# Four-layer sequence kernel: the last sequence's second and third adapter layer in tiles of 128 tokens, roles read one by one, and a new order of steps

**Profile.** The page is one execution under the profiler, slowest core; times in us unless marked ns, Lnnn a source line. Parts: engine busy times, 40 slices in busy tenths (PEclk is TensorE's granted clock), DMA queues, the critical chain, the costliest instruction groups (busy, mean ns, idle before and its releaser), DMA issues.

```text
span 185.3 us, 3099 instructions
## 1 busy us (share of the span) xinstructions
PE 177.8 (96%) x1085; PEld 157.1 (85%) x1085; DVE 102.3 (55%) x255; ACT 99.3 (54%) x200; POOL 51.7 (28%) x67
## 2 busy tenths in 40 slices
PE   5899999999999999999999999999999999999972
PEld 4679999998888888888888889888999999999651
DVE  1249779855666476445212377344751035656794
ACT  3156979497947667375134265336347164375240
POOL 2221075978403898000020000301020002103541
PEclk9999999999999999999999999999999999999998
DMA  5599321257306279200000000000000000000033
GB/s 170 132 302 346 100 79 76 78 154 176 107 8 214 65 158 283 74 0 0 0 0 0 0 4 0 2 0 0 7 0 4 0 0 4 0 0 0 4 111 115
DMA packets 7823, 12.84 MB, mean 69 GB/s; under 512 B 1136, under 2 KB 2176, under 8 KB 7808
## 3 DMA queue, kind: packets, MB, share of 16 engines
q1 hardware_dynamic: 7664, 12.38, 22.2%
q10 hardware_dynamic: 144, 0.26, 0.4%
HBM read 11.59 MB, written 1.05 MB: 68 GB/s over the span
## 4 chain that ended last, share of the span: by engine, by line
PE 87%; DVE 5%; SPq 3%; issue 1%; DMA 1%; ACT 1%; DVEq 0%; ACTq 0%
PE ring L1134 52%; PE acc L1362 12%; PE acc L1385 11%; PE ring L1224 2%; PE ring L1173 2%; PE ring L1229 2%; SPq L657 2%; PE ring L1256 2%; PE ring L1239 2%; DVE res L1099 1%; DVE bn L943 1%; DMA gb<-in_expert_rows 1%; DVE res L1118 1%; PE acc L1347 1%; PE ring L1243 1%
## 5 line engine op out<-in xcount | busy, mean ns | idle before, releaser
L1134 PE MATMUL ring<-attn,w 128*128 128x512 f32 (+1 forms) x240 | 48.4, 348 | 0.0
L746 ACT ACTIVATE hidden<-ring,sv 128x512 fp32r<-128x512 f32 (+1 forms) x40 | 24.2, 606 | 44.8 <-PE ring L1134 24.6
L1026 DVE TENSOR_TENSOR hidden<-ring,hidden 128x512 fp32r<-128x512 f32 (+1 forms) x40 | 23.2, 583 | 43.5 <-ACT ring L747 43.4
L1134 PEld LDWEIGHTS ring<-attn,w 128*128 128x128 f32 x240 | 38.9, 189 | 5.5
L706 POOL TENSOR_TENSOR w<-raw,w 128x512 fp32r<-128x512 f32 x17 | 21.8, 1285 | 28.7 <-DVE w L908 24.6
L720 POOL TENSOR_TENSOR rstd<-veps,mhalf 128x2 f32<-128x2 f32 x12 | 8.3, 692 | 71.2 <-DVE veps L949 71.1
L1134 PE MATMUL ring<-cms,w 128*128 128x256 f32 (+1 forms) x144 | 24.8, 319 | 0.0
L1362 PE MATMUL acc<-hidden,w 128*128 128x512 f32 x96 | 24.4, 394 | 0.0
L1385 PE MATMUL acc<-hidden,w 128*128 128x256 f32 (+1 forms) x132 | 23.3, 322 | 0.0
L747 ACT ACTIVATE ring<-ring,sv 128x512 f32<-128x512 f32 (+1 forms) x40 | 22.9, 573 | 0.0
L1134 PEld LDWEIGHTS ring<-cms,w 128*128 128x128 f32 x144 | 21.1, 190 | 2.0 <-DVE cms L1037 0.2
(11 more groups left out here) (124 smaller groups left out, 257.6 us busy)
## 6 DMA issues: line engine op xcount, KB each, us to landing
raw<-in_weights SPq DMA_DIRECT2D x24, 256.0 KB, 2.9
raw<-in_adapters SPq DMA_DIRECT2D x8, 256.0 KB, 3.5
raw<-in_adapters SPq DMA_DIRECT2D x4, 261.5 KB, 3.7
gb<-in_expert_rows SPq DMA_DIRECT2D x4, 256.0 KB, 6.1
out_x<-res SPq DMA_DIRECT2D x8, 128.0 KB, 1.8
res<-in_xs SPq DMA_DIRECT2D x3, 256.0 KB, 4.1
res<-in_xs ACTq DMA_DIRECT2D x1, 256.0 KB, 3.4
gb<-in_expert_rows SPq DMA_DIRECT2D x4, 4.0 KB
```

What stands on the lines that cost most here:

```text
L746: a.activation(hi, src, ACT.Gelu, bias=bias).then_inc(done, 1)
L1026: v.tensor_tensor(hidden[:, m % HID_SLOTS, LO, 0:w], ring[bank_of[("H1" if phase == 0 else "H2A", i, 0)]][:, 0:w], hidden[:, m % HID_SLOTS ...
L1134: ins = t.matmul(out, l, r, start=(start and n == 0), stop=(stop and n == len(todo) - 1))
```

**Old kernel.**

| | before |
|---|---|
| time, median of 3 runs | 187.55 us (187.2 to 187.57) |
| profiled execution: its time, its span | 187.1 us, 185.3 us |
| TensorE matmul busy | 177.8 us, 96% of the span |
| VectorE, ScalarE, GpSimd busy | 102.3, 99.3, 51.7 us |
| granted TensorE clock, mean | 0.997 of full |
| chain that ended last, by engine | TensorE 87%, VectorE 5%, SyncE's queue 3%, DMA 1%, ScalarE 1% |
| DMA | 12.84 MB, mean 69 GB/s |

**Task.**

```python
def adapter(role, x, Wd, bd, Wu, bu, gamma, beta):      # layers 0, 2 and 3, each with its own weights
    h = gelu(x @ Wd[role] + bd[role])                   # 256 -> 128
    y = x + h @ Wu[role] + bu[role]                     # 128 -> 256
    return layernorm(y) * gamma[role] + beta[role]

def middle(x, codes):                                   # layer 1
    attn = softmax((x @ Wq) @ (x @ Wk).T * V ** -0.5) @ (x @ Wv) @ Wp + bp
    cms = gelu(attn @ cW1 + cb1) @ cW2 + cb2 + one_hot(codes)      # 256 -> 1024 -> 256
    mod = gelu(concat(attn, cms) @ mW1 + mb1) @ mW2 + mb2          # 512 -> 1024 -> 256
    return clip(x + cms + mod, 0, 1)

x = adapter(role, x, ...)    # L0
x = middle(x, codes)         # L1
x = adapter(role, x, ...)    # L2
x = adapter(role, x, ...)    # L3
```

**Modification.** The order of steps is new throughout. For sequence 3, layers 2 and 3 are done per tile of 128 tokens with new step kinds (ZT, RT, DT, UT, NT, TT, FT, GT; the second digit is the tile), in plain fp32. SyncE reads the role of sequence 0 alone ahead of its first load and the four roles together only when a later adapter needs them; ScalarE's queue issues mn.2, x.0, and, after a role read of its own, the adapter of sequence 1. The engines that split weights and add biases are assigned anew. The closing WARM.7 is gone, and the opening warm-up products are 12 instead of 14.

```diff
--- before.py
+++ after.py
@@ -49,32 +49,33 @@
 SCHEDULE = """
-mn.0 WARM.13 WARM.1 BC.0 mn.1 RB.00 D.00 adp.00 adp.01 RB.01 x.1 BC.1 U.00 D.01 N.00 mn.3 mn.2 U.01 MN.0 T.00
...
-D.32 F.30 MOD.25 Z.30 Z.31 END.0 END.1 adp.23 U.32 D.23 U.23 F.32 G.30 D.31 N.23 U.31 T.23 F.31 RB.33 G.32
-D.33 G.31 U.33 F.33 G.33 WARM.7
+RB.00 mn.2 WARM.12 BC.0 D.00 mn.1 BC.1 adp.00 x.1 D.01 mn.0 RB.01 U.00 mn.3 N.00 U.01 adp.02 MN.0 T.00 x.2
+D.02 BC.2 N.01 MN.1 RB.02 w.0 Y.0 T.01 U.02 S.0 N.02 Y.1 E.0 V.0 S.1 T.02 V.1 PT.0 E.1 x.3 adp.01 w.1 Y.2 A.0
+PT.1 BC.3 S.2 adp.03 A.1 w.4 RB.03 w.2 w.6 w.5 V.2 D.03 H1.00 w.8 E.2 CB.0 w.16 H1.01 H1.02 w.3 H1.03 H1.04
+w.7 H1.05 CMS.00 w.10 adp.21 U.03 adp.22 CMS.01 CMS.02 N.03 PT.2 CMS.03 CMS.04 H1.06 w.11 w.9 w.12 H1.07
+CMS.05 CE.0 T.03 H2A.02 CMS.06 CMS.07 H2A.01 x.0 H2A.04 H2A.00 Y.3 H2B.00 w.13 H2B.01 H2B.02 w.15 H2A.03
+adp.20 S.3 H2B.03 MOD.00 MOD.01 w.14 w.18 E.3 A.2 H2B.04 H2A.06 w.17 H2A.07 H2A.05 PT.3 MOD.02 MOD.03 H2B.05
+V.3 H2B.06 H2B.07 MOD.04 A.3 MOD.05 Z.11 Z.10 Z.00 MOD.06 MOD.07 H1.10 Z.01 H1.11 ZC.1 RB.21 w.19 H2A.12 H1.12
+D.20 adp.30 CMS.10 H1.13 CMS.11 RB.20 D.21 H1.14 H1.15 U.20 U.21 N.20 adp.31 CMS.12 N.21 CMS.13 CMS.14 H1.16
+H1.17 H2A.14 T.20 CMS.15 CMS.16 CMS.17 H2A.11 H2A.13 H2A.10 H2A.20 CE.1 H2B.10 H2B.11 RB.31 adp.32 H2B.12
+H2B.13 MOD.10 H2A.15 H2B.14 MOD.11 H2A.17 H2B.15 MOD.12 MOD.13 T.21 MOD.14 RB.30 H2A.16 H2A.25 MOD.15 H2B.16
+H2A.22 H2B.17 RB.22 H2B.20 H2A.21 Z.20 H2A.23 MOD.16 Z.21 MOD.17 H2B.21 H2B.22 H2A.24 adp.23 adp.33 H2B.23
+MOD.20 D.22 D.30 U.22 U.30 RT.20 H2A.27 F.30 MOD.21 N.22 H2B.24 MOD.22 H2B.25 H2A.26 T.22 H2B.26 H2B.27 MOD.23
+RT.21 MOD.24 G.30 MOD.25 Z.30 RB.32 D.32 ZT.0 ZT.1 END.0 END.1 U.32 DT.20 DT.21 UT.20 UT.21 D.31 F.32 NT.20
+NT.21 G.32 U.31 TT.20 TT.21 F.31 RT.30 G.31 DT.30 RT.31 DT.31 UT.30 UT.31 FT.30 FT.31 GT.30 GT.31
 """
...
 SPLITS = """
-AP mn.1 w.6 x.0 x.3 w.1 w.2 w.11 adp.23
-AV adp.00 mn.2 adp.02 x.2 adp.21 w.9 adp.22 adp.31 adp.33
-PV adp.01 x.1 mn.3 w.15
-VP w.4 w.16 w.19 adp.32
-VV mn.0 w.3 w.13
+AP mn.3 w.1 adp.03 w.4 w.3 w.7 w.9 w.12 x.0 w.18 adp.30
+AV adp.01 w.6 adp.21 w.13
+PV mn.2 mn.1 adp.20
+VP adp.00 x.3 w.5 w.8 w.16 w.10 adp.22 w.15
+VV mn.0 adp.32
 """
...
 BIAS_ON = """
-A RB.01 RB.02 RB.31 RB.32 RB.33
-V RB.00 RB.20 RB.30
+A RB.00 RB.32 RT.30 RT.31
+V RB.21
...
 ROWS_ON = """
-VV N.00 N.01 N.02 N.03 N.20 N.21 N.22 N.23
+A NT.20 NT.21
+VV N.00 N.01 N.02 N.03 N.21 N.22
 """
...
+TURN_ON = """
+AA TT.20
+VA TT.21
+"""
...
-EARLY = "x.0"
+TURN_ON = """
...
+        def tile_in(l, kf, tt):
+
+            return (res[:, L] if l == 2 else last_in(L))[:, kf, tile(tt)]
+
+        def tile_bias(l, kf, tt):
+
+            return (yn[:, RT_AT] if l == 2 else res[:, L])[:, kf, tile(tt)]
+
+        def tile_bias_ready(eng, i):
+            l, tt = i
+            eng.wait_ge(dve["BC"], nth("BC", L))
+            if l == 2:
+                eng.wait_ge(*clipped(L, 0, "clip"))
+                eng.wait_ge(dve["ZT"], nth("ZT", tt))
+                eng.wait_ge(pe["T"], n_rows - 1)
+            else:
+                for kf in range(KF):
+                    eng.wait_ge(*half_turned(tt, kf))
+
...
+            role = {}
+
+            def know(b):
+
+                if b in role:
+                    return
+                if not role:
+                    role[b] = sp.value_load(roles[0:1, b:b + 1], min_val=0, max_val=E - 1)
+                    return
+                _, regs = nc.values_load_multi_w_load_instructions(roles[0:1, 0:B], engines=SP_ONLY, min_val=0,
+                                                                   max_val=E - 1)
+                role.update(zip(range(B), regs))
...
                     l, b = i
+                    know(b)
...
             mine = [p for p in PIECES if p not in early]
+            know(next(i[1] for kind, i in mine if kind == "adp"))
             for piece in mine:
-                if piece[0] == "adp" and not role:
-                    _, role = nc.values_load_multi_w_load_instructions(roles[0:1, 0:B], engines=SP_ONLY, min_val=0,
-                                                                       max_val=E - 1)
...
+                if kind == "GT":
+                    sp.wait_ge(dve["GT"], nth(kind, i))
+                    sp.dma_start(out[L, i[1] * P:(i[1] + 1) * P, :], yn[:, NT_AT, i[1], :]).then_inc(s_out, 16)
...
+                elif kind == "UT":
+                    l, tt = i
+                    pool.wait_ge(dve["UT"], nth("UT", i))
+                    pool.tensor_tensor(rstd[:, li[l], L, tt:tt + 1], veps[:, li[l], L, tt:tt + 1], mhalf[:, 0:1], ALU.pow)\
+                        .then_inc(pool_rstd_t, 1)
...
+                elif piece[0] == "adp":
+                    b = piece[1][1]
+                    mine = a.value_load(roles[0:1, b:b + 1], min_val=0, max_val=E - 1)
+                    a.dma_start(raw[:, place_of[piece][1], :], adapters0[bass.ds(mine, 1), :, :]
+                                .rearrange("o p n -> p (o n)")).then_inc(landed(piece)[0], 16)
+                    a.dma_start(landed_rows(b), expert_rows[bass.ds(mine, 1), 0:ROWS4 * V]
+                                .rearrange("o (l n) -> (o l) n", l=ROWS4)).then_inc(s_rows[b], 16)
+                    continue
...
+                elif kind == "DT":
+                    l, tt = i
+                    a.wait_ge(pe["DT"], nth("DT", i))
+                    a.activation(act_t[:, l - 2, tt, :], ring[bank_of[(kind, i, 0)]][:, 0:P], ACT.Gelu,
+                                 bias=ev(L, BD[l])).then_inc(act["DT"], 1)
...
+                elif kind == "NT" and tile_rows_on(i[1]) == "A":
+                    tt = i[1]
+                    a.wait_ge(dve["NT_nmr"], n_tile["A"][tt])
+                    a.wait_ge(pe["T"], n_rows)
+                    a.activation(yn[:, NT_AT, tt, :], ring[bank_of[("UT", i, 0)]][:, 0:V], ACT.Identity,
+                                 scale=rstd[:, li[2], L, tt:tt + 1], bias=nmr[:, li[2], L, tt:tt + 1])\
+                        .then_inc(act["NT"], 1)
...
+                elif kind == "ZT":
+                    z = res[:, L, KF - 1, tile(i)]
+                    v.wait_ge(pe["end"], KF)
+                    v.wait_ge(dve["CE_res"], res_count[chunk_of_group[LAST]])
+                    step(v.tensor_tensor(z, sums_of(L, KF - 1)[:, tile(i)], z, ALU.add))
+                    v.tensor_scalar(z, z, 0.0, 1.0, ALU.max, ALU.min).then_inc(dve["ZT"], 1)
...
+                elif kind == "UT":
+                    l, tt = i
+                    v.wait_ge(pe["UT"], nth("UT", i))
+                    step(v.bn_stats(bn[:, L, tt, :], ring[bank_of[(kind, i, 0)]][:, 0:V]))
+                    step(v.bn_aggr(mv[:, li[l], L, tt, :], bn[:, L, tt, :]))
+                    v.tensor_scalar(veps[:, li[l], L, tt:tt + 1], mv[:, li[l], L, tt, 1:2], LN_EPS, None, ALU.add)\
+                        .then_inc(dve["UT"], 1)
+                elif kind == "NT":
+                    n, tt = li[2], i[1]
+                    v.wait_ge(pool_rstd_t, nth("UT", i))
+                    if tile_rows_on(tt) == "A":
+                        v.scalar_tensor_tensor(out=nmr[:, n, L, tt:tt + 1], in0=mv[:, n, L, tt, 0:1], scalar=-1.0,
+                                               in1=rstd[:, n, L, tt:tt + 1], op0=ALU.mult, op1=ALU.mult)\
+                            .then_inc(dve["NT_nmr"], 1)
+                    else:
+                        v.wait_ge(pe["T"], n_rows)
+                        v.tensor_scalar(yn[:, NT_AT, tt, :], ring[bank_of[("UT", i, 0)]][:, 0:V], mv[:, n, L, tt, 0:1],
+                                        rstd[:, n, L, tt:tt + 1], ALU.subtract, ALU.mult).then_inc(dve["NT"], 1)
...
+                elif kind == "FT":
+                    n, tt = li[3], i[1]
+                    v.wait_ge(s_gb[L], 16)
+                    v.scalar_tensor_tensor(out=yn[:, NT_AT, tt, :], in0=ring[bank_of[("UT", i, 0)]][:, 0:V],
+                                           scalar=mv[:, n, L, tt, 0:1], in1=gb[:, L, 0, :], op0=ALU.subtract,
+                                           op1=ALU.mult).then_inc(dve["FT"], 1)
+                elif kind == "GT":
+                    n, tt = li[3], i[1]
+                    v.wait_ge(pool_rstd_t, nth("UT", i))
+                    v.wait_ge(dve["FT"], nth("FT", i))
+                    v.scalar_tensor_tensor(out=yn[:, NT_AT, tt, :], in0=yn[:, NT_AT, tt, :],
+                                           scalar=rstd[:, n, L, tt:tt + 1], in1=gb[:, L, 1, :],
+                                           op0=ALU.mult, op1=ALU.add).then_inc(dve["GT"], 1)
...
+                elif kind == "DT":
+                    l, tt = i
+                    t.wait_ge(*landed(("adp", (l, L))))
+                    for kf in range(KF):
+                        if l == 3:
+                            t.wait_ge(*half_turned(tt, kf))
+                        elif kf == 0:
+                            t.wait_ge(*clipped(L, 0, "clip"))
+                        else:
```

(79 more changed lines are left out.)

80 lines of the change are left out of this document (62 added, 18 removed).

**Predicted.** TensorE was taken to bound the middle, so only the two ends could shrink: 187.55 us less 1.5 us (opening) and 2.4 us (end) gave 183.65 us. Predicted 183.7 us, range 182.0 to 185.9 us.

**Outcome.** Faster: a run takes 0.8% less time than it did.

The changed kernel takes 186.07 us (186.0 to 186.08, 4 runs) against 187.51 us of the kernel before in the same runs: ratio 0.992, 95% interval 0.9904 to 0.9935, 1.44 us faster. The profiled execution has a span of 184.2 us (185.3 before).

A forecast was written before the change was run, and what follows sets the result against it.

The forecast's parts named there:

- 1.5 us off the opening: Opening: one role read alone, first on its queue, issues the adapter about 2 us earlier; counted as 1.5 us.
- 2.4 us off the end: End, sequence 3's chain: tiles hide some 0.45 us in each of about eight stages, 3.6 us, less 1.2 us.
- the DMA engines' load: Behind the opening: DMA engines run at 0.97 of their time, which should take back part of the 2 us.
- The middle is full: Middle: TensorE busy 40.00 of 40 us from 80 us; the new order removes no products, finds no idle time; counted nothing.
- the way to the other side: Late weights, some 3 us attention-stage wait for splits, tiles bound by ScalarE's queue: about 188.2 us; slower 0.07.

**Why the prediction was wrong.**

The forecast was 183.65 us, 1.5 us off the opening and 2.4 us off the end. Measured are 186.07 us against 187.51 us. The direction held, and the result lies 0.17 us outside the range of 182.0 to 185.9 us. Both terms were sized too large, and a third, small one had been put at nothing.

**The cause of what was measured.** The kernel is 1.44 us faster by three parts that the timelines separate. The tail, from the end of the last MOD product to VectorE's last instruction, went from 13.37 to 12.60 us: 0.77 us. With the tiled tail alone put into the kernel before, the tail took the same 12.60 us and the kernel was 0.66 us faster (ratio 0.9963, 0.995 to 0.9976). The opening, up to the first attention product, gave 0.43 us (mean 18.34 us in four profiles, 17.91 us in five). The stretch between these gave 0.25 us (151.63 and 151.38 us in the mean, the same 952 products of TensorE), where I had counted nothing because the new order removes no product. That sums to 1.45 us. Profiles of one opening scatter by up to 0.5 us at the first attention product, so the share of the opening is the least certain of the three. The 0.25 us come with the new order of the middle and the engines assigned anew there: with the tiled tail alone the stretch took 151.66 us, with the role reads alone 151.67 us. What in it gave them was not isolated.

**"Tiles hide about half of each of eight stages, 3.6 us, less 1.2 us for smaller pieces": the term that was mis-sized, 2.4 us where 0.77 us came.** The step that failed is that a stage of tile 0 runs beside the next stage of tile 1. That needs two different engines. I had also read the kernel before as one in which each engine finishes both tiles before the next starts; but TensorE turned tile 0 from 175.88 us on, while VectorE normalised tile 1 until 176.19 us, so part of the overlap was there already. Piece by piece, from the timelines:

- From the first statistics of layer 3 to the last instruction everything is VectorE's, except for GpSimd's power: 3.05 us before, 3.15 us after. The forecast took the gain of several stages here, and there is none. The new order itself lets VectorE do the statistics of both tiles, then the first multiply of both, then the last multiply-add of both. Where the whole tail took one pass of averages and one addition of epsilon for both tiles, 1.29 us from the start of the statistics to its end (180.04 to 181.33 us), the tiles take 1.57 us (178.78 to 180.35 us).
- From the first statistics of layer 2 to both tiles' normalised rows it became longer, 3.15 us before and 3.48 us after. VectorE does tile 1's statistics and then F of sequence 2 (173.76 to 174.63 us) before it comes back to tile 0.
- The gain came at the borders: 0.38 us until the first statistics of layer 2, 0.20 us between normalised and turned rows, and 0.62 us from the turned rows to layer 3's first statistics (2.30 to 1.68 us), where TensorE, ScalarE and VectorE alternate and tile 0 does go ahead. In sum 0.38 - 0.33 + 0.20 + 0.62 - 0.10 = 0.77 us.

Smaller pieces were dear as well. In the tail an addition from the sum banks takes 0.42 us on 256 columns and 0.28 us on 128, a gelu 0.48 and 0.37 us, and GpSimd's power 0.69 us for two columns and 0.55 us for one. The Trainium skill, in "VectorE: DVE Perf Modes", section "The TRN2 errata — SBUF-src ops pay a fixed extra latency per instruction", gives (N+151)/0.96 ns for an fp32 tensor_tensor add and says that it was measured at widths of 512 and 2048. An estimate by it is 424 and 291 ns for these two widths, and the trace agrees with 0.42 and 0.28 us, though one operand here comes from the sum banks.

**What did not hold the tiles up.** I first took the other sequences' work on VectorE for the reason, as VectorE is busy for 9.21 of 9.66 us from the first statistics on, and the chain that ended last stays on it for all of that time. With the last layer's multiplies of sequences 1 and 2 made two columns wide, 2.1 us less work for VectorE, the tail took 12.42 us instead of 12.60 us and the kernel was 1.41 us faster than before instead of 1.44 us; the kernel before did not move (ratio 1.001). So that work cost the tail 0.18 us, and the high busy share was no sign that its sum set the end. With it gone, the chain that ended last went over sequence 1's up product on TensorE and that product's statistics on VectorE, which stand in the one list ahead of tile 1's last turned piece, to turned rows at the same time (7.75 us after the last MOD product, 7.77 us in the changed kernel). Taking another 0.42 us off ScalarE's bias left the tail at 12.41 us. Moving sequence 1's up product behind the transpositions finished the turned rows 0.7 us sooner and made the tail 0.9 us longer, 13.32 us: tile 0's statistics of layer 3 then started 0.77 us after their product, behind a multiply of sequence 1 that waited for GpSimd's power. The tiles share each engine's list with sequence 1, and what one place gives, another takes. What the tiles would be worth with nothing in between stays open: with sequence 1's layer left out TensorE's clock fell, and that run can't be compared.

**"The role is read alone, the adapter is issued 2 us earlier, 1.5 us arrive": the first half held, the second didn't.** The issue came 1.98 us earlier, at 3.59 us. The first product started 0.78 us earlier in this profile, and 1.24 us in the mean (8.54 us in four profiles with the old opening, 7.30 us in five with the new one). In this profile the adapter was no longer what it waited for: the twelve warm-up products ahead of it ended at 7.48 us, and TensorE went on without a wait. At the first attention product 0.43 us of the gain was left, because the new opening doesn't hang on the first product. It hangs on the down product of sequence 1, which the new order puts ahead of the up product of sequence 0, and whose expert rows ScalarE's queue issued at 4.59 us. In five profiles the first product starts between 6.70 and 8.05 us, but that down product between 9.05 and 9.42 us, and the first attention product always 8.62 to 8.66 us behind it; in four of the five TensorE waited for a load just ahead of that down product, 0.15 to 1.11 us, and in the fifth the first product itself ended only at 9.18 us. The up product of sequence 0 thus starts 3.06 us behind the first product instead of 1.77 us, and the normalised rows of sequence 0, which the transpositions need, were done at 14.98 us instead of 14.50 us, though the product of the attention weights ahead of them starts 1.13 us earlier in the mean (13.77 and 12.64 us). With the reads put into the old order the first attention product started at 17.69 us and the kernel took 0.3 us less (ratio 0.998, 0.997 to 0.9991). I had blamed a possible loss on the DMA engines' load; that load fell instead, from 0.97 to 0.60 between 8 and 14 us. What the opening would give with the two products in the old order and all else new is open: the run that swapped them moved GpSimd's bias too, TensorE waited 2.22 us for it, and the kernel became slower by about 1.7 us.

**"The middle is full, so what arrives early there arrives early at the end": held.** With the up product of sequence 0 moved ahead in the opening, the first attention product came 1.61 us later; the last MOD product ended 1.62 us later. With the role reads alone, the first came 0.40 us earlier and the second 0.37 us earlier (169.35 us). Of the way to the other side that the forecast named, a wait of some 3 us for splits in the attention stage, 0.32 us came.

**What to carry to other kernels.**

Cutting a serial tail in two pays only where consecutive stages run on different engines; where one engine does several in a row, count no overlap, add the fixed cost of the smaller instructions, and look for the borders between engines and for what overlaps there already. When one list orders every engine, moving a step for one engine moves it for all: read the waits of each engine that has a part in it before counting the move as a gain. An earlier start is worth what reaches the first instruction of the saturated stretch, so measure there and not at the first product, and find in several profiles which product it moves with.

**What the runs showed of the hardware.**

Less work made the kernel slower. With sequence 1's third layer left out of the kernel before, four of five executions showed a mean granted clock of 0.979 to 0.991 and took up to 189.62 us, 2.2 us above the kernel before, which showed 0.996 or more in 52 executions. The fifth, the profiled one, kept the full clock and took 187.32 us, although TensorE had only 1.80 us of work in the 5 us from 173 to 178 us. In the tiled kernel with the same left out the granted clock fell from 1.00 to 0.57, most of the time at the lower of its two levels, after TensorE had been idle for 1.99 us of waiting for ScalarE's rows, and the eight down products of the last layer took 434 ns each in the mean instead of 301 ns. The Trainium skill says in "TensorE: Matmul & The Clock Gate", Part 1, section "What's actually happening", that the clock is held down by default and that activity releases it; the fall to 0.57 behind the idle stretch agrees. The other sequences' products between the steps of a long chain thus do a second job: they keep the clock up for the chain, which had 1.00 with them in the same stretches. An idle stretch doesn't always cost it: in the profiled execution of the kernel before without that layer TensorE waited 2.45 us and the clock stayed at 1.00. A lower clock also came with nothing left out: with only the opening altered, one of nine executions (the role reads alone, 189.61 us at 0.987) and four of twelve (the moved up product, 189.25 to 189.79 us at 0.983 to 0.991) had one; what those openings have in common was not tested.

Reading one role into a register, first thing on SyncE's queue, let the next issue go at 2.99 us, and at 2.77 to 3.09 us in the six other profiles with that read; reading four kept the queue silent from 1.59 to 5.57 us, 3.98 us. The opening also varies by itself: with the same opening, the first product started between 6.70 and 8.05 us in five profiles, and the first attention product between 17.70 and 18.04 us. Part of it lies in the warm-up products: the last six took 2.76 us in the changed kernel's profile and 1.68 us in the quickest of the five.
